# Layer-norm statistics by bn_stats over two interleaved tiles, joined without GpSimd

**Profile.** One profiled execution on the slowest core, in us unless ns is written; L12 is line 12 of the kernel. 1 busy time (PEld: TensorE's weight loads), 2 busy tenths in 40 slices (PEclk: granted clock), 3 DMA queues, 4 the chain that ended last, 5 costly groups with the idle time before them and its releaser, 6 DMA issues. The chain is left out here.

```text
span 1021.3 us, 9501 instructions
## 1 busy us (share of the span) xinstructions
PE 852.4 (83%) x2387; PEld 396.3 (39%) x2387; DVE 923.8 (90%) x1114; ACT 749.9 (73%) x1230; POOL 913.8 (89%) x555
## 2 busy tenths in 40 slices
PE   6588888889989898989979898997989888787763
PEld 3233434344434344334434344343433434333341
DVE  4689999999999999999999999999999999999921
ACT  5775867777878778787978878787877877673645
POOL 1379999999999999999999999999999999999722
PEclk9889999999999999999999999999999999898877
DMA  2434445344544544445453535344454444545100
GB/s 67 178 127 148 164 154 170 132 166 136 172 140 145 180 153 155 157 135 176 134 178 124 188 133 176 134 168 141 154 171 139 160 141 136 166 136 163 41 22 21
DMA packets 55896, 144.93 MB, mean 142 GB/s; under 512 B 5114, under 2 KB 22562, under 8 KB 55842
## 3 DMA queue, kind: packets, MB, share of 16 engines
q1 hardware_dynamic: 54466, 144.30, 41.7%
q10 hardware_dynamic: 1376, 0.03, 0.1%
HBM read 139.08 MB, written 5.24 MB: 141 GB/s over the span
## 5 line engine op out<-in xcount | busy, mean ns | idle before, releaser
L339 POOL TENSOR_TENSOR prod<-h,bc 128x1024 f32<-128x1024 f32 x256 | 600.4, 2358 | 36.1 <-DVE h L736 35.4
L736 DVE TENSOR_TENSOR_SCAN h<-da,dbu 128x512 f32<-128x512 f32 x512 | 597.6, 1208 | 26.9 <-ACT da L579 26.9
L789 PE MATMUL y_acc<-prod,ident 128*128 128x512 f32 x1024 | 500.4, 621 | 30.2 <-POOL prod L339 29.7
L579 ACT ACTIVATE da<-dt,neg_a 128x512 f32<-128x512 f32 x512 | 349.8, 686 | 222.1 <-DVE h L736 220.6
L789 PEld LDWEIGHTS y_acc<-prod,ident 128*128 128x128 f32 x1024 | 194.7, 198 | 270.8 <-issue 194.3
L664 DVE TENSOR_TENSOR dbu<-dtu_ps,bc 128x1024 f32<-128x1024 f32 x205 | 246.3, 1202 | 2.2 <-issue 2.2
L847 PE MATMUL misc<-hT,tap_wT 128*128 128x512 f32 (+3 forms) x256 | 123.5, 600 | 9.7 <-ACT hT L407 8.8
L345 POOL TENSOR_TENSOR dbu<-dtu,bc 128x1024 f32<-128x1024 f32 x47 | 112.1, 2385 | 0.0
L847 PEld LDWEIGHTS misc<-hT,tap_wT 128*128 128x128 f32 x256 | 47.7, 191 | 75.8 <-issue 53.9
L785 PE MATMUL y_acc<-xz,diag_d 128*128 128x512 f32 x64 | 34.2, 661 | 22.6 <-DVE yg L675 22.6
L824 PE MATMUL misc<-low,dt_wT 128*128 128x512 f32 x64 | 31.1, 608 | 16.1 <-DVE o L697 15.4
(11 more groups left out here) (109 smaller groups left out, 900.7 us busy)
## 6 DMA issues: line engine op xcount, KB each, us to landing
bc<-bc_scratch SPq DMA_DIRECT2D x128, 1024.0 KB, 5.2
xr<-in_L_attn_x SPq DMA_DIRECT2D x16, 256.0 KB, 3.1
out<-o SPq DMA_DIRECT2D x16, 256.0 KB, 5.1
bc_scratch<-low SPq DMA_DIRECT2D x16, 64.0 KB, 4.8
h<-in_L_attn_in_proj_w SPq DMA_DIRECT2D x1, 256.0 KB, 3.6
h<-in_L_attn_out_proj_w SPq DMA_DIRECT2D x1, 128.0 KB
h<-in_L_ffn_W_r SPq DMA_DIRECT2D x1, 64.0 KB
h<-in_L_ffn_W_k SPq DMA_DIRECT2D x1, 64.0 KB
```

The costliest lines, as they stand in the source:

```text
L339: nc.gpsimd.tensor_tensor(prod[:, t % PROD_RING], h[:, t % H_RING], c_row(t), ALU.mult).then_inc(prod_made, 1)
L579: nc.scalar.activation(da[:, half], dt[:, u % 2, half], ACT.Exp, scale=neg_a[:, half, s:s + 1]).then_inc(da_made, 1)
L736: nc.vector.tensor_tensor_scan(h[:, t % H_RING, half], da[:, half], dbu[:, t % DBU_RING, half], 0.0, ALU.mult, ALU.add).then_inc(scanned, 1)
L789: last = nc.tensor.matmul(y_acc[:, half], ident[:], prod[:, t % PROD_RING, half], start=False, stop=(s == S - 1))
```

**Starting point.**

| | before |
|---|---|
| median of 3 runs | 1022.14 us (1018.6 to 1022.65) |
| the profiled execution | 1023.1 us, span 1021.3 us |
| VectorE (DVE) busy | 923.8 us, 90% |
| GpSimd (POOL) busy | 913.8 us, 89% |
| TensorE (PE) busy | 852.4 us, 83% |
| ScalarE (ACT) busy | 749.9 us, 73% |
| mean granted TensorE clock | 0.950 of full speed |

**Computes.**

```python
def _layernorm(x, axis=-1, eps=1e-05):
    m = jnp.mean(x, axis=axis, keepdims=True)
    v = jnp.var(x, axis=axis, keepdims=True)
    return (x - m) / jnp.sqrt(v + eps)

x = x + _layernorm(_L0_attn_ref(_layernorm(x), ln_gamma, ln_beta, ...))   # selective scan, 256 channels x 16 states
x = x + _layernorm(_L0_ffn_ref(_layernorm(x), W_r, W_k, W_v, mu_r, mu_k))
# _L0_attn_ref(h) is h + mamba(layernorm(h) * gamma + beta)
```

**Change tried.** One bn_stats now takes two tiles, read with their elements alternating (row of tile j, row of tile j+1, row of tile j, ...), so its even half is a whole row of the one tile and its odd half a whole row of the other. A point has 8 bn_stats of 256 elements in place of 16 of 128, and the six joining operations on GpSimd are gone. ScalarE reads the sums of squared deviations from `bn` itself and makes the negated mean with a small activation ahead of the exponential. `log_var`, `rstd` and `shift` stand two steps earlier than they did, and the waits of `statistics` on VectorE hang on that activation.

```diff
-POINT_AT = {"stats": (-43, 0), "shift": (-39, 0), "log_var": (-39, 0), "rstd": (-39, 1)}
+POINT_AT = {"log_var": (-41, 0), "rstd": (-41, 1), "shift": (-41, 0)}
...
-        bn = sb("bn", [P, 16, 6])
...
+        bn = sb("bn", [P, 8, 6])
+        stat = bn[:].rearrange("p k (j c) -> p (k j) c", j=2)
+        mean, square_sum = stat[:, :, 1], stat[:, :, 2]
...
-            def statistics(p):
...
-                nc.gpsimd.tensor_tensor(sum_m2[:], bn[:, :, 1:3], bn[:, :, 4:6], ALU.add).then_inc(stat_read, 1)
-                nc.gpsimd.tensor_tensor(dif[:], bn[:, :, 1], bn[:, :, 4], ALU.subtract).then_inc(stat_read, 1)
...
-                nc.gpsimd.tensor_tensor(dif_w[:], dif[:], weight_col[:].to_broadcast([P, 16]),
-                                        ALU.mult).then_inc(dif_made, 1)
-                nc.gpsimd.tensor_tensor(neg_mean[:], sum_m2[:, :, 0], neg_half_col[:].to_broadcast([P, 16]),
-                                        ALU.mult).then_inc(mean_made, 1)
...
-                nc.gpsimd.tensor_tensor(sq[:], dif_w[:], dif[:], ALU.mult).then_inc(sq_made, 1)
...
-                nc.gpsimd.tensor_tensor(var[:], sq[:], sum_m2[:, :, 1], ALU.add).then_inc(var_made, 1)
...
             def log_var(p):
-                act.wait_ge(var_made, p + 1)
-                nc.scalar.activation(lns[:, 0:12], var[:, 0:12], ACT.Ln, bias=eps_col[:], scale=1.0 / P)
...
+                front, attn, mid, last = p, p - 4, p - 5, p - 6
+                for u, semaphore in ((front, bn_front), (attn, bn_attn), (mid, bn_mid), (last, bn_out)):
+                    if 0 <= u < UNITS:
+                        act.wait_ge(semaphore, u + 1)
+                wait(act, shift_made, p)
+                nc.scalar.activation(lns[:, 0:12], square_sum[:, 0:12], ACT.Ln, bias=eps_col[:], scale=1.0 / P)
...
+                nc.scalar.activation(neg_mean[:], mean, ACT.Identity, scale=-1.0).then_inc(stat_read, 1)
...
             def rstd(p):
...
+                act.wait_ge(stat_read, p + 1)
                 nc.scalar.activation(r[:, p % STAT_RING], lns[:], ACT.Exp, scale=-0.5).then_inc(rstd_made, 1)
...
             def statistics(src, col, semaphore, p):
-                wait(dve, stat_read, 2 * p)
-                for j in range(TILES):
-                    last = nc.vector.bn_stats(bn[:, col + j, :], src[:, j, :])
+                wait(dve, stat_read, p)
+                for j in range(0, TILES, 2):
+                    last = nc.vector.bn_stats(bn[:, (col + j) // 2, :], src[:, j:j + 2, :].rearrange("p j d -> p d j"))
                 last.then_inc(semaphore, 1)
```

More of the change, by code:

```diff
@@ L157, in mamba_sandwich @@
         neg_one_col = sb("neg_one_col", [P, 1])
-        weight_col = sb("weight_col", [P, 1])
-        neg_half_col = sb("neg_half_col", [P, 1])
         tap_wT = sb("tap_wT", [P, HALVES, TAPS, P])
@@ L193, in mamba_sandwich @@
         o = sb("o", [P, 2, TILES, P])
-        bn = sb("bn", [P, 16, 6])
-        sum_m2 = sb("sum_m2", [P, 16, 2])
-        dif = sb("dif", [P, 16])
-        dif_w = sb("dif_w", [P, 16])
+        bn = sb("bn", [P, 8, 6])
+        stat = bn[:].rearrange("p k (j c) -> p (k j) c", j=2)
+        mean, square_sum = stat[:, :, 1], stat[:, :, 2]
         neg_mean = sb("neg_mean", [P, 16])
-        sq = sb("sq", [P, 16])
-        var = sb("var", [P, 16])
         lns = sb("lns", [P, 20])
@@ L224, in mamba_sandwich @@
         bn_front, bn_attn, bn_mid, bn_out = sem("bn_front"), sem("bn_attn"), sem("bn_mid"), sem("bn_out")
-        stat_read, dif_made, mean_made = sem("stat_read"), sem("dif_made"), sem("mean_made")
-        sq_made, var_made = sem("sq_made"), sem("var_made")
-        ln_made, rstd_made, shift_made = sem("ln_made"), sem("rstd_made"), sem("shift_made")
+        stat_read, ln_made, rstd_made, shift_made = sem("stat_read"), sem("ln_made"), sem("rstd_made"), sem("shift_made")
         hn_made, silu_made = sem("hn_made"), sem("silu_made")
@@ L306, in _ @@
                                     base=0, pattern=[[-1, P]], channel_multiplier=1).then_inc(ident_made, 1)
-            def statistics(p):
[L309 to L314, removed]
-                nc.gpsimd.tensor_tensor(sum_m2[:], bn[:, :, 1:3], bn[:, :, 4:6], ALU.add).then_inc(stat_read, 1)
-                nc.gpsimd.tensor_tensor(dif[:], bn[:, :, 1], bn[:, :, 4], ALU.subtract).then_inc(stat_read, 1)
-                pool.wait_ge(stat_read, 2 * p + 2)
-                nc.gpsimd.tensor_tensor(dif_w[:], dif[:], weight_col[:].to_broadcast([P, 16]),
-                                        ALU.mult).then_inc(dif_made, 1)
-                nc.gpsimd.tensor_tensor(neg_mean[:], sum_m2[:, :, 0], neg_half_col[:].to_broadcast([P, 16]),
-                                        ALU.mult).then_inc(mean_made, 1)
-                pool.wait_ge(dif_made, p + 1)
-                nc.gpsimd.tensor_tensor(sq[:], dif_w[:], dif[:], ALU.mult).then_inc(sq_made, 1)
-                pool.wait_ge(sq_made, p + 1)
-                wait(pool, ln_made, p)
-                nc.gpsimd.tensor_tensor(var[:], sq[:], sum_m2[:, :, 1], ALU.add).then_inc(var_made, 1)
             def shift_of(p):
                 pool.wait_ge(rstd_made, p + 1)
-                pool.wait_ge(mean_made, p + 1)
                 nc.gpsimd.tensor_tensor(shift[:, p % STAT_RING], neg_mean[:], r[:, p % STAT_RING, 0:16],
@@ L346, in _ @@
                                             ALU.mult).then_inc(dbu_pool, 1)
-                p = unit_at("stats", t)
-                if p is not None:
-                    statistics(p)
                 p = unit_at("shift", t)
@@ L409, in log_var @@
             def log_var(p):
-                act.wait_ge(var_made, p + 1)
-                nc.scalar.activation(lns[:, 0:12], var[:, 0:12], ACT.Ln, bias=eps_col[:], scale=1.0 / P)
-                nc.scalar.activation(lns[:, 16:20], var[:, 12:16], ACT.Ln, bias=eps_col[:], scale=1.0 / P)
-                nc.scalar.activation(lns[:, 12:16], var[:, 12:16], ACT.Ln, bias=eps_sq_col[:],
+                front, attn, mid, last = p, p - 4, p - 5, p - 6
[4 more added lines that the diff above has]
+                nc.scalar.activation(lns[:, 0:12], square_sum[:, 0:12], ACT.Ln, bias=eps_col[:], scale=1.0 / P)
+                nc.scalar.activation(lns[:, 16:20], square_sum[:, 12:16], ACT.Ln, bias=eps_col[:], scale=1.0 / P)
+                nc.scalar.activation(lns[:, 12:16], square_sum[:, 12:16], ACT.Ln, bias=eps_sq_col[:],
                                      scale=(1.0 + EPS) / P).then_inc(ln_made, 1)
+                nc.scalar.activation(neg_mean[:], mean, ACT.Identity, scale=-1.0).then_inc(stat_read, 1)
             def rstd(p):
@@ L590, in _ @@
             nc.vector.memset(neg_one_col[:], -1.0)
-            nc.vector.memset(weight_col[:], P / 4.0)
-            nc.vector.memset(neg_half_col[:], -0.5)
             nc.vector.memset(bn[:], 0.0)
```

**Effect.** Run time went down by 0.88%.

The changed kernel took 1011.66 us (median of 6 runs, 1010.16 to 1014.53) against 1022.22 us for the kernel before (6 runs, 1018.6 to 1022.86). The ratio is 0.9912, 95% interval [0.9894, 0.9931]: 9 us faster, with 7 to 11 us inside the interval. The profiled execution took 1012.78 us, its span is 1011.0 us.

The account below looks back on a forecast made before the run. The prediction took VectorE to set the pace inside the run, with every statistics point exposed at the end. Its terms summed as 1022 - 8 - 2 + 3 - 5 = 1010 us, range 1003 to 1036 us.

Parts of the forecast that it names:

- GpSimd's lighter load: Between the scans, seven small GpSimd operations, 1.4 us a unit, taken off mostly become waiting and are worth little by themselves.
- Fewer bn_stats: On VectorE inside the run, eight instructions fewer a unit save 0.5 us, 8 us over 16 units.
- less waiting for `x1`: Inside the run, about 2 us of VectorE's statistics waiting for GpSimd's x1 may go as well.
- later decays: Inside the run, ScalarE's added copy may give some 3 us back, as VectorE's scans wait for decays.
- The ends: 1.2 us less at each of three statistics points behind the last scan and one at the start, 5 us together.
- The strongest way to slower: VectorE's alternating bn_stats read costs a second element time per jump: 30 us in all, near 1042 us; chance 30%, partial cost included.
- the forecast's rival: In VectorE's merged bn_stats, each jump between two tiles costs a second element time, 0.3 us more a pair; chance 30%.

**Why the prediction was right.**

**What gave the gain.** Forecast were 12 us (1022 to 1010 us); measured were 9 us by the ratio, with 7 to 11 us inside the interval, and 10.3 us between the two profiled runs. The gain came from two separate places of about equal size. Between the first and the last scan VectorE sets the pace, and merged bn_stats gave it 5.9 us less to do there; the stretch shrank by 5.3 us. Behind the last scan each of three layer norms waits for its statistics, and there the six GpSimd operations between bn_stats and the logarithm were on the path: without them, and with ScalarE's added copy, each point is 1.38 us shorter. Each half was shown by undoing it alone: with bn_stats on one tile of 128 elements again (the odd half of each row left out, nothing joined) the ratio to the kernel before was 0.9955, and with the six operations back on the path 0.9960, against 0.9912 for the whole change; 0.43% and 0.48% of 1022 us are 4.4 and 4.9 us, 9.3 us together, where the whole change gave 9.0 us. The earlier places of `log_var`, `rstd` and `shift` were not undone alone; that sum leaves nothing for them beyond the noise of about 2 us.

**GpSimd's lighter load is worth little by itself: right.** The forecast counted seven operations; six leave, and the 1.4 us a point is theirs. The forecast read it from the waits: no scan waited for GpSimd, while GpSimd waited 12.4 us for scans in 800 us. The six operations put back where they lie on no path left the ratio at 0.9913, and GpSimd's own wait for scans fell from 26.9 to 8.7 us between 120 and 920 us. GpSimd's 89% busy did not make it a bottleneck. An effect of about 2 us, half the width of that interval, can't be excluded: in that profile the time between the first and the last scan was 924.0 us against 922.1 us.

**Fewer bn_stats: right in kind, 8 us forecast, 6 us measured.** The forecast took 0.06 us of each instruction as fixed, from a product's rate of 1.18 ns an element. Measured over the span, 256 instructions took 54.8 us and 128 merged ones take 47.9 us: 0.054 us for each instruction saved, 6.9 us in all, 5.9 us of it between the scans. Two of the four groups in the kernel before:

```profile
L601 DVE BATCH_NORM_STATS2 bn<-o 128x6 f32<-128x128 f32 x64 | 13.8, 279 | 0.1
...
L601 DVE BATCH_NORM_STATS2 bn<-v 128x6 f32<-128x128 f32 x64 | 13.6, 275 | 0.0
```

On average one of 128 elements lasts 0.277 us and one of 256 lasts 0.416 us, so 128 more elements cost 0.14 us; the next one starts before the last has ended, and only 0.05 us is saved.

**Two small terms inside were wrong and partly cancelled, by luck.** The forecast gave 2 us for less waiting for `x1`, the GpSimd tile that one group of bn_stats reads, and took 3 us for later decays. VectorE's wait for `x1` grew from 2.9 to 3.4 us, and its wait for decays over the whole scan stretch from 26.9 to 28.1 us. Together they cost 1.7 us where the forecast had 1 us; a wait of 1.1 us for TensorE went away, and VectorE's idle time between the scans grew by 0.6 us. With the bn_stats term 7 us were forecast there, and 5.3 us measured.

**The ends: 5 us forecast, 5.1 us measured, but not as forecast.** The forecast put 1.2 us at each of three points at the end and 1.2 us at the start. The start gave nothing. The timeline of the changed kernel there (start us, us, instruction; idle before and its releaser in brackets):

```profile
6.72 1.65 ACT L402 ACTIVATE hn<-xr,shift,r 128x128 f32<-128x128 f32 x4 [0.31 <-POOL shift L303]
...
9.42 0.41 DVE L587 COPY z_wT<-y_acc 128x256 f32<-128x256 f32 x1
...
9.89 0.71 PEld L769 LDWEIGHTS misc<-ident,hn 128*128 128x128 f32 x4 [2.11 <-DVE z_wT L587]
```

The same in the kernel before:

```profile
8.10 1.65 ACT L427 ACTIVATE hn<-xr,shift,r 128x128 f32<-128x128 f32 x4 [0.27 <-POOL shift L331]
...
9.87 0.72 PEld L796 LDWEIGHTS misc<-ident,hn 128*128 128x128 f32 x4 [2.22 <-DVE z_wT L614]
```

The first normalization starts at 6.72 us where it started at 8.10 us, but its transposes start at 9.89 us, in the kernel before at 9.87 us: they wait for the weights, which VectorE copies until then. The step that failed is the assumption that the first point lies on the path as the last ones do. At the end the points gave 1.38 us each in place of 1.2 us, since from the first bn_stats to the operation that waits for it 0.79 us pass in place of 0.95 us. The remaining 1 us lies in the gaps between the points, which TensorE's work fills: the second matmul of the last key, for one, took 1.42 us against 1.64 us before, in a stretch whose mean granted clock was 0.80 against 0.78. No run shows that the change did this; two profiles of the changed kernel differ by 1.9 us there. That the ends still summed to the forecast is luck.

**The strongest way to slower, an alternating read at half rate (1042 us): fell.** The same instruction over two tiles in a row took 0.406 to 0.414 us, over alternating elements 0.412 to 0.421 us, where the forecast's rival had 0.3 us more. The Trainium skill, "Advanced Engine Details and Errata", section "SBUF Cachelines", says that a different 16-byte line at each access brings a penalty, without a size. In this kernel consecutive reads lie 512 bytes apart, and the measurement shows 4 to 7 ns in 410: the rule is not borne out for this instruction.

**What to carry to other kernels.**

Ask of each engine that gets lighter whether another waits for it in that stretch: GpSimd was 89% busy, yet nearly all of 17 us less work on it was waited away, while 6 us on VectorE came through almost whole. A chain of small dependent operations costs its full latency where no other work covers it, so the same six operations cost nothing clear of 2 us of noise in the steady stretch and 4 to 5 us at the end. At the start of a kernel, look for what ends last (here the weights) before counting a shorter path.

**What the runs showed of the hardware that was not expected.**

The changed kernel's two profiles agree within 0.4 us up to 955 us and then part by 1.9 us more. In the first one TensorE's two matmuls for a key, two records each, ran so (start us, us, instruction):

```profile
955.31 2.08 PE L835 MATMUL misc<-fT,mix_now 128*128 128x512 f32 x2 [3.29 <-ACT fT L376]
957.18 1.91 PE L836 MATMUL misc<-fT,mix_before 128*128 128x512 f32 x2
...
963.31 0.38 PE L848 MATMUL misc<-mix_now,fT 128*128 128x128 f32 x2
```

In the second one:

```profile
954.95 1.12 PE L835 MATMUL misc<-fT,mix_now 128*128 128x512 f32 x2 [3.29 <-ACT fT L376]
955.91 1.02 PE L836 MATMUL misc<-fT,mix_before 128*128 128x512 f32 x2
...
960.21 0.38 PE L848 MATMUL misc<-mix_now,fT 128*128 128x128 f32 x2
```

Both followed 3.29 us of idle TensorE. Busy time by stretch of the first profile from 955 to 960 us (columns as above):

```profile
955.00:960.00 5.00, 4.69 (x6) 2.12 (x7) 4.60 (x5) 3.54 (x8) 4.00 (x3) 0.50 0.00 0
```

The same of the second:

```profile
955.00:960.00 5.00, 5.00 (x12) 2.33 (x13) 4.25 (x4) 3.64 (x8) 4.00 (x3) 1.00 0.00 0
```

The granted clock was 0.50 in the first and 1.00 in the second, that is 1.2 and 2.4 GHz. TensorE then ran without a gap, and work further on (L848) began at 963.31 against 960.21 us. Of this delay 1.9 us were still there at the end of the kernel: behind the last scan the first profile took 48.28 us, the second 46.34 us:

```profile
962.36:1008.70 46.34, 24.42 (x100) 15.86 (x98) 8.88 (x20) 24.83 (x54) 9.87 (x10) 0.77 0.08 23
```

It may be one reason why equal runs of a kernel differ: 19 runs of the kernel before lay at 1018.3 to 1019.1 us (8 of them) and 1021.3 to 1023.4 us (11), with nothing between. In the eight profiles of this case the first of these matmuls (two records) took 2.07 or 2.08 us in six and 1.12 us in two, and from the end of the last scan to the bn_stats of `v` 13.1 to 13.4 us passed in the six and 10.4 us in the two. The two are the changed kernel's second profile and that of the kernel with both engines' old load and only the short path, and both lie in the quicker group of their kernel's runs; of the six, five lie in the slower group, and the sixth had no second run beside it. The kernel before and the changed kernel's first profile are among the six, so the two stretches behind the last scan that the gain was read from are alike in this. Why TensorE got the full clock in one run and not in the other, the traces don't show, and no run changed this alone.
